# Query chunks upwards with the diagonal last, and both FFNs by chunk, woven into attention

## The diff under test

Query chunks go from the first up to the last, and in a chunk the diagonal units come last; ROT moves from 14 to 22, and the job lists and GpSimd's sums are laid out anew. The first FFN runs chunk by chunk: the rows of a chunk are loaded, normalised, multiplied, rooted, added and normalised for attention on their own, the last two while attention runs on the first. The second FFN's chunks are normalised and transposed inside the last pair ("fin", "xt"), its first up product stands ahead of the last pair's last two attend steps, and each chunk is updated when its own sum of squares ("ss") is there. The down product is computed with tokens on the partitions, sixteen matmuls of 128 x 128 for a chunk instead of four of 512 columns, so that y is not transposed. Square roots are powers on GpSimd, except those of the first chunk. The ternary weights are made from transposed weights in PSUM, all on VectorE. The hidden layer and its squares get buffers of their own.

```diff
-ROT = 14
+ROT = 22
 def causal_units(chunks):
     units = []
-    for c in reversed(range(chunks)):
+    for c in range(chunks):
+        units += [(c, jt, 0) for jt in range(TPC * c)]
         units += [(c, TPC * c + k, P * k) for k in range(TPC)]
-        units += [(c, jt, 0) for jt in reversed(range(TPC * c))]
     return units
...
-    POOL_SUMS = (8, 11, 14, 22, 25, 33)
+    POOL_SUMS = (6, 14, 17, 26, 29, 32)
+    FIRST_POOL_SUMS = (14, 17)
     JOBS = [
+        (22, "WT", 0, 1), (24, "den", 2, 0), (24, "Q", 0, 1), (26, "out", 2, 0), (28, "K", 0, 1), (30, "V", 0, 1),
+        (32, "Q", 1, 1), (34, "K", 1, 1), (36, "V", 1, 1), (38, "Q", 2, 1), (40, "den", 3, 0), (42, "out", 3, 0),
+        (44, "den", 0, 1), (44, "WoT", 0, 1), (46, "out", 0, 1), (48, "K", 2, 1), (50, "V", 2, 1), (52, "den", 1, 1),
+        (54, "out", 1, 1), (56, "Q", 3, 1), (58, "K", 3, 1), (60, "V", 3, 1),
     ]
+    FIRST_JOBS = [
+        (-1, "WT", 0, 0), (-1, "ss", 0, 0), (-1, "ss", 1, 0), (-1, "xa", 0, 0), (-1, "K", 0, 0), (-1, "Q", 0, 0),
+        (-1, "V", 0, 0), (-1, "ss", 2, 0), (-1, "xa", 1, 0), (-1, "Q", 1, 0), (0, "WoT", 0, 0), (0, "K", 1, 0),
+        (2, "V", 1, 0), (4, "den", 0, 0), (4, "xa", 2, 0), (6, "out", 0, 0), (6, "Q", 2, 0), (8, "ss", 3, 0),
+        (10, "K", 2, 0), (12, "den", 1, 0), (12, "V", 2, 0), (14, "out", 1, 0), (16, "xa", 3, 0), (18, "Q", 3, 0),
+        (20, "K", 3, 0), (20, "V", 3, 0),
+    ]
+    LAST_JOBS = [
+        (22, "fin", 0, 0), (24, "den", 2, 0), (24, "fin", 1, 0), (26, "out", 2, 0), (28, "fin", 2, 0), (30, "xt", 0, 0),
+        (32, "xt", 1, 0), (34, "xt", 2, 0), (UNITS, "den", 3, 0), (UNITS, "out", 3, 0), (UNITS, "ss", 0, 0),
+        (UNITS, "fin", 3, 0), (UNITS, "ss", 1, 0), (UNITS, "xt", 3, 0), (UNITS, "ss", 2, 0), (UNITS, "ss", 3, 0),
+    ]
+    FIRST_STEPS = [(0, "update", 2), (3, "norm", 2), (10, "update", 3), (13, "norm", 3)]
+    LAST_STEPS = [(27, "norm", 0), (29, "norm", 1), (32, "norm", 2)]
+    CHAIN = {"K": 1, "Q": 1, "den": 3, "xt": 1}
...
+    ROOTS = [("norm", 0, 1), ("norm", 0, 2), ("norm", 0, 3), ("rms", 0, 0), ("ln", 0, 0), ("rms", 0, 1), ("ln", 0, 1),
+             ("rms", 0, 2), ("ln", 0, 2), ("rms", 0, 3), ("ln", 0, 3), ("norm", 1, 0), ("norm", 1, 1), ("norm", 1, 2),
+             ("rms", 1, 0), ("norm", 1, 3), ("rms", 1, 1), ("rms", 1, 2), ("rms", 1, 3)]
+    ASKED = [e for e in ROOTS if e[0] != "rms"]
...
+                for t in range(TPC):
+                    for f in range(FT):
+                        if t == 0:
+                            pe.wait_ge(gelu_done, FT * n + f + 1)
+                        last = pe.matmul(Y(k, r)[:, P * t:P * (t + 1)], h[:, r % 2, f, P * t:P * (t + 1)],
+                                         w_dn_t[:, f, :], start=(f == 0), stop=(f == FT - 1))
...
+            turn_weights(0, lambda f: w_up_nat[:, f, :], w_up_loaded)
+            threshold(0)
+            turn_weights(1, lambda f: w_dn_nat[:, P * f:P * (f + 1)], w_dn_loaded)
+            threshold(1)
+            turn_xn(0)
+            up(0, 0)
+            first_job("WT", 0)
+            down(0, 0)
+            turn_xn(1)
+            up(0, 1)
+            first_job("ss", 0)
+            turn_xn(2)
+            up(0, 2)
+            down(0, 1)
+            turn_xn(3)
+            up(0, 3)
+            first_job("ss", 1)
+            first_job("xa", 0)
+            down(0, 2)
+            first_job("K", 0)
+            first_job("Q", 0)
+            down(0, 3)
+            first_job("V", 0)
             pe.wait_ge(gelu_done, FT * CHUNKS)
+            score(0, 0, score_job(FIRST_JOBS, 0), fresh=True)
+            pe.wait_ge(x_updated, 2)
+            score(0, 1, fresh=True)
+            first_job("ss", 2)
+            score(0, 2, fresh=True)
+            score(0, 3, fresh=True)
+            first_job("xa", 1)
+            first_job("Q", 1)
...
+            for s in range(ROT, UNITS - 2, 2):
+                two_slots(PAIRS - 1, s, LAST_JOBS, LAST_BASE)
...
             up(1, 0)
+            attend(PAIRS - 1, UNITS - 2)
+            attend(PAIRS - 1, UNITS - 1)
+            last_job("den", 3)
             up(1, 1)
             down(1, 0)
+            last_job("out", 3)
+            last_job("ss", 0)
+            last_job("fin", 3)
             up(1, 2)
             down(1, 1)
+            last_job("ss", 1)
+            last_job("xt", 3)
             up(1, 3)
             down(1, 2)
+            last_job("ss", 2)
             down(1, 3)
+            last_job("ss", 3)
...
+            high_part(0)
+            gelus(0, 0)
+            squares(0, 0)
+            high_part(1)
+            gelus(0, 1)
+            high_part(2)
+            squares(0, 1)
+            gelus(0, 2)
+            high_part(3)
             normalise_xa(0)
...
+            def root(kind, k, r):
+                if kind == "rms":
+                    pool.wait_ge(side_taken, ss_job(k, r) + 1)
+                    ins = pool.tensor_tensor(root_out[:, 0, tiles_of(r)], root_in[:, 0, tiles_of(r)], half[:, 0, :],
+                                             ALU.pow)
+                else:
+                    pool.wait_ge(root_asked, ASKED.index((kind, k, r)) + 1)
+                    if kind == "norm":
+                        ins = pool.tensor_tensor(root_out[:, :, tiles_of(r)], root_in[:, :, tiles_of(r)], half[:, :, :],
+                                                 ALU.pow)
+                    else:
+                        ins = pool.tensor_tensor(ln_scale[:, tiles_of(r)], root_in[:, 0, tiles_of(r)], minus_half[:, :],
+                                                 ALU.pow)
+                ins.then_inc(root_done, 1)
...
+            def update_first(r):
+                update(0, r)
+                dve.wait_ge(x_updated, r + 1)
+                statistics(r)
+                dve.tensor_scalar(root_in[:, 0, tiles_of(r)], mv[:, tiles_of(r), 1], LN_EPS, None,
+                                  ALU.add).then_inc(root_asked, 1)
...
             def update(k, r):
+                tiles = tiles_of(r)
+                rooted("rms", k, r)
+                step(dve.tensor_scalar(small[:, tiles], root_out[:, 0, tiles], RMS_EPS, 2.0, ALU.add, ALU.mult))
+                step(dve.reciprocal(scale_t[:, tiles], small[:, tiles]))
+                dve.wait_ge(down_done, CHUNKS * k + r + 1)
+                y = y_kept[:, r - 2, :] if k == 0 and r >= 2 else Y(k, r)
                 for t in range(TPC):
+                    i = TPC * r + t
+                    ins = dve.scalar_tensor_tensor(X[:, i, :], y[:, P * t:P * (t + 1)], scale_t[:, i:i + 1], X[:, i, :],
+                                                   ALU.mult, ALU.add)
                 ins.then_inc(x_updated, 1)
...
+            def ternarise(i, w):
+                dve.wait_ge(w_turned, i + 1)
+                dve.wait_ge(thr_ready, 2 * (i + 1))
+                step(dve.tensor_scalar(tern_neg[:, :], psum[:, 6 + i, :], thr[:, 2 + i:3 + i], None, ALU.is_lt))
+                dve.scalar_tensor_tensor(w, psum[:, 6 + i, :], thr[:, i:i + 1], tern_neg[:, :], ALU.is_gt,
+                                         ALU.subtract).then_inc(tern_stored, 1)
...
+            load_statistics(0)
+            normalise(0, 0)
+            ternarise(0, w_up_t[:, :])
+            low_part(0)
+            load_statistics(1)
+            ternarise(1, w_dn_t[:, :, :].rearrange("p t d -> p (t d)"))
+            first_take("WT", 0)
+            normalise(0, 1)
+            load_statistics(2)
+            low_part(1)
+            normalise(0, 2)
+            load_statistics(3)
+            first_take("ss", 0)
+            low_part(2)
+            normalise(0, 3)
+            update_first(0)
+            low_part(3)
+            shift(0)
+            first_take("ss", 1)
+            first_take("xa", 0)
+            update_first(1)
+            first_take("K", 0)
+            first_take("Q", 0)
+            shift(1)
+            keep_y(2)
+            first_take("V", 0)
+            keep_y(3)
+            first_take("ss", 2)
+            first_take("xa", 1)
+            first_take("Q", 1)
+            for u in range(AHEAD):
+                add_probs(0, u, FIRST_POOL_SUMS)
+            for s in range(ROT):
                 for i, e in enumerate(FIRST_JOBS):
+                    if e[0] == s:
+                        take(i, 0, e, 0, chain_before(FIRST_JOBS, i), first=True)
+                add_probs(0, s + AHEAD, FIRST_POOL_SUMS if s + AHEAD < ROT else POOL_SUMS)
+                for at, what, r in FIRST_STEPS:
+                    if at == s and what == "update":
+                        update_first(r)
+                    elif at == s:
+                        normalise_xa(r)
             with dve.Fori(0, PAIRS - 1) as p:
                 for s in range(ROT, ROT + UNITS):
                     slot(p, s, JOBS, p * NJ + NFJ, p * NC + NFC)
             for s in range(ROT, UNITS):
+                slot(PAIRS - 1, s, LAST_JOBS, LAST_BASE, (PAIRS - 1) * NC + NFC)
```

(238 more changed lines are left out.)

558 lines of the change are left out of this document (198 added, 360 removed), and 4 rows, old and new, of the table JOBS.

## What the kernel has to compute

```python
def _ternary_linear(x, w):
    alpha = jnp.mean(jnp.abs(w))
    w_t = jnp.sign(w) * (jnp.abs(w) > 0.5 * alpha)
    rms = jnp.sqrt(jnp.sum(x * x, axis=-1, keepdims=True)) / jnp.sqrt(d)
    return jnp.einsum('bsd,fd->bsf', x / (rms + 1e-8), w_t)

def _L0_ffn_ref(x, w_up, w_down):                 # 128 -> 512 -> 128
    return _ternary_linear(gelu(_ternary_linear(x, w_up)), w_down)

x = x + 0.5 * _L0_ffn_ref(_layernorm(x), w_up, w_down)
x = x + _L0_attn_ref(_layernorm(x), Wq, Wk, Wv, Wo)
x = x + 0.5 * _L0_ffn_ref(_layernorm(x), w_up, w_down)
```

## Where the time went without the edit

| what | before |
|---|---|
| median of 3 runs | 742.07 us (742.04 to 742.5) |
| the profiled execution, its own time | 744.27 us |
| span of the profile | 742.5 us |
| TensorE (PE) busy | 702.3 us, 95% |
| ScalarE (ACT) busy | 596.1 us, 80% |
| VectorE (DVE) busy | 550.1 us, 74% |
| GpSimd (POOL) busy | 265.5 us, 36% |
| mean granted TensorE clock | 0.984 |

### One profiled run, no edit

The page is one execution under the profiler, slowest core; times in us unless marked ns, Lnnn a source line. Parts: engine busy times, 40 slices in busy tenths (PEclk is TensorE's granted clock), DMA queues, the critical chain, the costliest instruction groups (busy, mean ns, idle before and its releaser), DMA issues.

```text
span 742.5 us, 13925 instructions
## 1 busy us (share of the span) xinstructions
PE 702.3 (95%) x4554; PEld 351.8 (47%) x4554; DVE 550.1 (74%) x847; ACT 596.1 (80%) x678; POOL 265.5 (36%) x207
## 2 busy tenths in 40 slices
PE   2978999999999999999999999999999999999786
PEld 1643545454455444544444544545454454444354
DVE  5356677896789587977787878867895789678853
ACT  3857978888877988798879887988788987999574
POOL 3421224325242434324342343243425242345142
PEclk9997999999999999999999999999999999999999
DMA  3000000000000000000000000000000000000002
GB/s 99 0 12 1 1 5 12 1 2 1 14 0 0 0 14 0 0 0 9 6 0 0 4 11 0 0 4 11 0 0 0 4 0 0 0 1 1 0 1 57
DMA packets 9524, 4.98 MB, mean 7 GB/s; under 512 B 672, under 2 KB 9376, under 8 KB 9504
## 3 DMA queue, kind: packets, MB, share of 16 engines
q1 hardware_dynamic: 8832, 4.20, 2.1%
q10 hardware_dynamic: 672, 0.52, 0.2%
HBM read 3.67 MB, written 1.05 MB: 6 GB/s over the span
## 4 chain that ended last, share of the span: by engine, by line
PE 87%; DVE 8%; ACT 2%; issue 1%; DMA 1%; POOL 0%; DVEq 0%; SPq 0%; ACTq 0%; POOLq 0%
PE psum L446 31%; PE psum L427 29%; PE psum L375 9%; PE psum L381 4%; PE psum L406 4%; PE psum L401 4%; PE psum L315 3%; DVE psums L985 2%; DVE stats L809 1%; DVE X L875 1%; DMA X<-in_L_attn_x_dram 1%; PE psum L304 1%; PE psum L291 1%; PE psum L305 1%; DVE xn L839 1%
## 5 line engine op out<-in xcount | busy, mean ns | idle before, releaser
L649 ACT ACTIVATE clamped<-psum 128x1024 f32<-128x1024 f32 (+1 forms) x320 | 274.3, 888 | 85.6 <-PE psum L427 85.4
L985 DVE TENSOR_TENSOR psums<-psums,probs 128x1024 f32<-128x1024 f32 (+3 forms) x240 | 256.6, 1069 | 65.9 <-POOL psums L775 53.6
L446 PE MATMUL psum<-probs,V 128*64 128x512 f32 (+3 forms) x1280 | 263.0, 532 | 0.0
L427 PE MATMUL psum<-Qs,K 64*128 64x512 f32 (+3 forms) x1920 | 236.3, 378 | 0.4 <-ACT clamped L649 0.4
L427 PEld LDWEIGHTS psum<-Qs,K 64*128 64x128 f32 x1920 | 158.7, 184 | 133.3 <-issue 58.1
L775 POOL TENSOR_TENSOR psums<-psums,probs 128x1024 f32<-128x1024 f32 x48 | 114.3, 2381 | 282.9 <-DVE psums L985 282.9
L669 ACT ACTIVATE probs<-clamped 128x2048 f32<-128x2048 f32 x96 | 184.0, 1916 | 8.5 <-ACT clamped L649 1.3
L768 POOL TENSOR_TENSOR probs<-probs,causal 128x256 f32<-128x256 f32 x128 | 121.0, 951 | 119.7 <-ACT probs L660 118.7
L446 PEld LDWEIGHTS psum<-probs,V 128*64 128x64 f32 x1280 | 87.0, 137 | 140.8 <-issue 129.4
L660 ACT ACTIVATE probs<-clamped 128x1024 f32<-128x1024 f32 (+3 forms) x128 | 93.9, 734 | 0.0
L375 PE MATMUL psum<-xaT,WT 128*64 128x512 f32 x256 | 70.8, 635 | 1.0 <-DVE xaT L945 1.0
(11 more groups left out here) (100 smaller groups left out, 427.6 us busy)
## 6 DMA issues: line engine op xcount, KB each, us to landing
X<-in_L_attn_x_dram SPq DMA_DIRECT2D x4, 256.0 KB, 5.5
out_dram<-X SPq DMA_DIRECT2D x4, 256.0 KB, 2.4
raw_qkv<-in_L_attn_Wq_dram SPq DMA_DIRECT2D x8, 64.0 KB, 1.8
raw_qkv<-in_L_attn_Wk_dram SPq DMA_DIRECT2D x8, 64.0 KB, 1.9
raw_qkv<-in_L_attn_Wv_dram SPq DMA_DIRECT2D x8, 64.0 KB, 2.0
raw_o<-in_L_attn_Wo_dram SPq DMA_DIRECT2D x8, 64.0 KB, 1.9
w_up_nat<-in_L_ffn_w_up_dram ACTq DMA_DIRECT2D x1, 256.0 KB, 4.2
w_dn_nat<-in_L_ffn_w_down_dram ACTq DMA_DIRECT2D x1, 256.0 KB, 5.0
```

Source lines behind the costliest of these rows:

```text
L427: last = pe.matmul(S(slot)[:, a, off:CH], K1[rows, kp, P * jt:P * (jt + 1)], Qs[rows, qp, CH * c + off:CH * (c + 1)], start=(n == 0), stop ...
L446: last = pe.matmul(o, V[:, jt, DH * a:DH * (a + 1)], probs[:, u % PBUF, a, off:CH], start=first, stop=last_one)
L649: act.activation(clamped[:, u % CBUF, :, off:CH], S(u % 2)[:, :, off:CH], ACT.Tanh, scale=SCALE / SOFTCLAMP).then_inc(clamp_done, 1)
L985: dve.tensor_tensor(total, total, new, ALU.add).then_inc(summed, 1)
```

## Forecast, written ahead of the run

TensorE was taken to bound the kernel wherever attention runs, so gains come from the ends: 12 (head) + 8 (tail) + 3 (transposes of y, net) = 23 us, hence 719 us, range 709 to 731 us.

## On the chip

Change in run time: +4.3%.

The kernel became slower: 774.34 us median (773.58 to 774.48, 4 runs) against 742.08 us (742.04 to 742.5, 4 runs), a ratio of 1.0431 (95% interval 1.0413 to 1.0449). The profiled execution after has a span of 772.7 us against 742.5.

The account below looks back on a forecast made before the run.

Parts of the forecast that it names:

- Weaving or reordering can win almost nothing: Attention loop, 100 to 700 us: TensorE is busy 594.86 of 600 us, so the gain must come from the two ends.
- The way to slower: Denominator jobs one slot after a chunk's last unit: TensorE waits 1.1 us, 35 us lost, 754 us; chance of slower 0.06.
- Head: Kernel start to first attention: about 12 us won, 4 from the earlier start, 5 from the hole, 3 from the clock.
- the hole at 50 to 60 us: Gap between FFN and attention, TensorE idle 6.8 us: 5 us won by letting attention begin on chunk 0.
- The clock term: Head, 50 to 70 us: granted clock only about 0.66; 3 us counted as won from the clock.
- Tail: Kernel end, from 710 us: updating by chunk and first FFN pieces ahead of the last attention products give 8 us.
- Transposes of y: Down product lands token-major: 32 of 48 transposes of yT go, about 4 us won, less perhaps 1 for smaller matmuls.

## Looking back

### Why the prediction was wrong

The forecast was 719 us, 23 us faster; the kernel takes 774.34 us, 32 us slower. **The main cause is that GpSimd's sums of probabilities now run beside VectorE's denominators in the attention loop, where the forecast had set no loss.** GpSimd adds for 2.38 us just when VectorE makes a denominator; VectorE's copy of 128 x 512 floats from SBUF to SBUF, 0.43 us alone, then takes 1.78 us or more, the output product on TensorE waits 1.6 us for its weight once in a pair of heads, and a pair takes 80.6 us and twice 82.3 in place of 78.3. With three sums moved by one unit, and nothing else, the copy is back at 0.43 us in 24 of 32 instances, a pair at 78.5 us, and the kernel at 760.18 us: 14.2 of the 32 us. GpSimd's powers cost another 7.4 us: with multiplications in their place, which leaves the roots out, the kernel takes 766.96 us. With both changes, and the last pair's sums of chunk 3 done by VectorE, the kernel is at 750.01 us: three quarters of the loss are GpSimd's.

The Trainium skill, "SBUF — State Buffer", section "SBUF: two separate sides", states that VectorE and GpSimd share one pair of SBUF ports, and that a GpSimd operation and a VectorE operation in a two-port mode, or one with two SBUF inputs where GpSimd's reads SBUF, shut each other out: whichever starts first keeps the pair for the whole instruction. This trace agrees for the copy, which began 0.50 us after the start of a GpSimd sum and ended 0.27 us after its end; beside GpSimd's work VectorE's transposes kept their 0.71 us and its operations that read PSUM their 0.69 us.

Step by step:

- **"Weaving or reordering can win almost nothing" in the attention loop.** This is the step that failed. Nothing was to be won, but a loop in which TensorE is busy 470.0 of 470 us can lose, and apart from one named risk the loss was set at zero. It was 17.4 of the 30.2 us of span. The page before gave a sign that could have been read: VectorE idled 53.6 us waiting for GpSimd's sums, and none of its 32 denominator copies ran beside one. With the new lists 23 of them do, and VectorE's wait for the sums is 9.5 us. That the old idle time is what kept the two apart was not tested by itself.
- **The way to slower** that was named, TensorE waiting at the denominator jobs, 1.1 us four times in each of eight pairs, 35 us, so 754 us. That a loop without slack could lose was right, the place was not: the denominator job itself waited 0.8 us once in the whole kernel. The wait stood one job later, at the output product (1.6 us once in a pair, and 0.4 us once more), and its source was the copy's length. With the weight's job moved ahead of the denominator the wait passed to the other operand and a pair stayed at 80.4 us.
- **Head (the first FFN and the first pair), 12 us to win; it lost 5.4.** The first score did come 10 us earlier (56.5 against 66.6 us). But until the last denominator of the first pair TensorE idled 25.8 us after (157 less 131.2) and 24.1 us before (151 less 126.9): the hole at 50 to 60 us was not removed, it was spread over the FFN and the first attention chunks, where each chunk now waits for its own split (four times 1.5 to 1.7 us), its own root and its own denominator. The larger part of the loss is busy time, 131.2 us against 126.9. The clock term, 3 us to win, had the wrong sign: the mean granted clock of the head was 0.93, against 0.95 before. The powers were not priced at all; a GpSimd power takes a mean of 1.08 to 1.96 us where ScalarE's root took 0.2, and with multiplications in their place the head is 4.7 us shorter.
- **Tail (the last pair and the second FFN), 8 us to win; it lost 7.4.** Behind the last product with V the time did fall, from 51 to 42.5 us, as forecast. But the pieces moved ahead of it lengthened the last pair, from 71 to 86 us (from the last denominator of the seventh pair to that product). Work that is moved from behind attention into an attention bound by TensorE is free only on the other engines, and there VectorE was busy 18.98 of 20 us from 710 to 730 us, two of its normalisations stretched from 1.1 to 3.0 and 3.5 us, and TensorE waited 4.5 us for one of them and ran at 1.2 GHz behind it. The stretch is only a part of that wait: with the last pair's sums of chunk 3 on VectorE the same normalisation took 1.1 us, the wait for it was 2.0 us, and one of 3.8 us came at the next.
- **Transposes of y, 4 us to win, less 1 for smaller matmuls.** The transposes of yT fell from 6.4 to 2.6 us as forecast, but the down product went from 28.9 to 33.6 us, partly in stretches of lower clock: the 1 us was 4.7, and nothing is left of the gain.

What is left with these three changes, 750.01 us against 743.25 us of the kernel before in the same runs, is not GpSimd's sums in the loop, which takes 471 us again. The new order moves TensorE's idle time and does not remove it: 42.1 us in that profile against 40.2 before, with 3.5 us more of busy time. Which of its pieces cost these last 7 us stays open; a part may still be GpSimd's, since the third normalisation inside the last pair takes 2.25 us beside its masks where an undisturbed one takes 1.12. Transposing the first FFN's chunks one step earlier on top of that gave 747.97 us, too near to settle.

### What to carry to other kernels

Where GpSimd and VectorE share a loop, a schedule has to keep GpSimd's operations away from the VectorE copies and scalings from SBUF to SBUF that the critical engine waits for; compare an operation's mean time before and after, since a stretched copy of an unchanged line is the sign. Idle time that one engine spends waiting for another may be what keeps them apart, though no run here tested that by itself. When work is moved into a stage that another engine fills, count the idle time of the bound engine up to the same point of the program in both kernels; an earlier start of the next stage is no gain by itself. Count its busy time too: here 12.4 of the 30.2 us lost were busy time of TensorE, at a mean granted clock of 0.968 in place of 0.984.

### What was not expected of the hardware

- A GpSimd power on 128 x 4 to 128 x 8 floats took a mean of 1.08 to 1.96 us, a multiplication of the same shape 0.25 to 0.52 us. The shortest powers took 1.0 us on 128 x 4 and 1.6 us on 128 x 8, the shortest multiplications 0.2 us on either: the power, not the shape, is most of what it pays for.
- A wait of 1.6 us of TensorE had an after-effect: in two of six loop pairs the granted clock fell to 1.2 GHz behind it and the pair took 82.3 in place of 80.6 us, and again in two of six with the powers made multiplications. With the wait at 1.25 us, or gone, no loop pair of the profiles did so.
